# Moving the second batch's front into the first batch's attention and MLP, and new shares at the end of a Mamba scan

## The chip, the cores and the metric

The kernel is written in Bass for one Trainium2 chip and runs as one program on one core. The metric is the device time of one execution in microseconds (us), lower is better. Before the change, three timed runs gave a median of 503.82 us (499.47 to 504.32).

## The reference

For x of shape (2, 1024, 128), in float32, one block is computed per batch (cut to what matters here):

```python
xn = rmsnorm(x, norm_m_w)
x_ssm, z = split(xn @ in_proj_w.T)                       # 256 channels each
x_ssm = silu(causal_conv(x_ssm, conv_w) + conv_b)        # 4 taps
Bp, Cp, dt_raw = split(x_ssm @ x_proj_w.T)               # 16, 16, 1
delta = softplus(dt_raw @ dt_w.T + dt_b)
h_t = exp(delta_t * A) * h_(t-1) + delta_t * B_t * x_t   # 256 channels x 16 states, over 1024 steps
y = sum(h_t * C_t) + x_ssm * D_skip
h1 = x + (y * silu(z)) @ out_proj_w.T
h2 = h1 + causal_attention(rmsnorm(h1)) @ o_w.T          # 4 heads, 2 KV heads
h3 = h2 + (silu(xn3 @ gate_w.T) * (xn3 @ up_w.T)) @ down_w.T
s = layernorm(x + h3)
out = layernorm(s + gelu(s @ w1 + b1) @ w2 + b2)
```

## The kernel before, in words

Activations lie transposed, features on the 128 partitions and 1024 time steps along the free axis, in two chunks (c) of 512. All 8 PSUM banks are handed out by hand. Each engine has its own written-out program, and a semaphore joins every producer to its consumer; each engine works strictly in its written order, and so does SyncE (SP), which issues every DMA.

A batch has these stages, and the two batches (b) run one after the other:

- **Front.** `first_squares`, `meansq` and `rstd` give the inverse RMS of x (squares on ScalarE, a mean by matmul, Ln and Exp on ScalarE), `first_norm` the normed `xn_sb` (L737). TensorE projects and convolves (L1188, `conv` at L1073), VectorE's `convolve` and gates give `xs_sb`; then TensorE projects dt (L1091) and B, C (L1097), and ScalarE and VectorE form delta and delta times u (`delta_sb`, `du_sb`).
- **Scan.** 32 pairs k, a pair being one of 16 states in one of 2 chunks, for both halves (h) of the channels. ScalarE makes the decay (L563), VectorE scans (L889), and GpSimd (POOL) multiplies by a row of C (L415), which SP loads, spread over the partitions, from a DRAM copy (`rows`) that `store_rows` writes. TensorE adds the products up with an identity (`sums`, L1174), three pairs behind. A pair's input, the drive, is made in one of three ways: by VectorE from a row of B that TensorE spreads (`spread_b` L1103, `drive` L839); by GpSimd from a loaded row (`POOL_PAIRS`, L401); or by TensorE with a diagonal that ScalarE makes (`PE_PAIRS`, L1147, L528). The skip term (L1160), the output projection (L1182), the norm ahead of attention and q and k of chunk 0 lie inside the last pairs. `finish_y` (L845) multiplies the sum by the gate.
- **Attention.** Score tiles and their maxima (`scores` L1282, `head_max` L927) first, then transposed scores, Exp, values. Between the first tiles lie the rest of the output projection and the norm of chunk 1 (`squares`, `meansq`, `rstd`, `attention_norm` L914) and q, k and v of chunk 1.
- **MLPs.** A gated one, then the one of the second reference part: `mlp_first` (L1439), Gelu (L702), second layer (L1455, L1457) into banks 6 and 7, and the output's statistics and norm on VectorE (L1031 to L1042), with Ln and Exp on ScalarE (L711, L714). SP stores the output (L317).

At the end of batch 0, x of batch 1 is loaded, squared between the Gelus (L429), its mean squares follow the first MLP layer on TensorE, and its norm stands on VectorE ahead of the output's statistics; the projection and convolution of batch 1 stand behind the whole second layer. In DRAM and row loads, SP's order at the boundary is: x, the output's two halves, the rows of B and C of batch 1, then the loads of single rows.

In the names of rows, `ps` is PSUM, `crow_sb` and `brow_sb` are loaded rows of C and B, `hc_sb` is the product of state and C, and `e_sb`, `l_sb`, `du_sb`, `dt_sb`, `delta_sb` are reused under other names (`xn2_sb` in `e_sb`, `attn_sb` and `q_sb` in `l_sb`, `h1_sb` in `zs_sb`, `y_sb` in `dt_sb`, `s_sb` in `delta_sb`, `gelu_sb` in `crow_sb` and `pooldrive_sb`).

## Time and profile before

| | |
|---|---|
| three timed runs | 499.47, 503.82, 504.32 us |
| the profiled execution | 500.48 us, its span 498.7 us, 1.8 us around it |
| mean granted TensorE clock | 0.966 of full speed |
| TensorE matmul / weight load busy | 419.4 us (84%) / 210.4 us (42%) |
| VectorE busy | 358.6 us (72%) |
| ScalarE busy | 277.2 us (56%) |
| GpSimd busy | 211.2 us (42%) |
| DMA | 25.25 MB, 51 GB/s over the span |

The stages in the profiled execution: batch 0 has its front until about 32 us, its scan until 147, attention until 212 and the MLPs until 255; batch 1 its front from 252 to 275, its scan until 389, and the rest until 498.7. A busy share is a mean over stages in which different engines wait, and TensorE's is modelled at its ends, so a share says little about the bound of one stage. Times of rows are us from the span's start; in brackets stands the idle time of that engine just before, and who ended it.

### The profile page before, as it was taken

Reading aid. Unit: us, or ns where it says so; the run is one execution under the profiler, and the core shown is the slowest. Engines: PE = TensorE matmul, PEld = TensorE weight load, DVE = VectorE, ACT = ScalarE, POOL = GpSimd, SP = SyncE. Lnnn points to the kernel's source line nnn. Section 1 sums busy time; section 2 is a strip of 40 time slices with the busy share of each in tenths; the row PEclk is TensorE's granted clock in tenths of the full one; section 3 lists DMA queues with packets and bytes.
Section 4 is the critical chain, followed back from the end, with each engine's and each line's share of the span. In section 5 each row is a group of like instructions: output and inputs, shape, how many; then the busy total and the mean of one; then the engine's idle time right before and its main releaser. Section 6 shows DMA issues by size and latency. Waiting matters only on the chain. (4 is left out here: it accounts for less than half of the span.)

```text
span 498.7 us, 5758 instructions
## 1 busy us (share of the span) xinstructions
PE 419.4 (84%) x2062; PEld 210.4 (42%) x2062; DVE 358.6 (72%) x392; ACT 277.2 (56%) x520; POOL 211.2 (42%) x113
## 2 busy tenths in 40 slices
PE   3848699889997779889978578998999877997985
PEld 1314266546543332333643235555654343332345
DVE  3799989879856657564267999988887576574614
ACT  4654986766312337755746578768561132577370
POOL 3419899999810000001000698999994000000010
PEclk9987999989999999999999599998999999999998
DMA  6042233343100000001013222424320000000001
GB/s 250 0 131 73 76 89 85 95 114 109 43 1 1 0 3 0 1 0 42 1 43 73 94 78 74 110 75 116 111 85 0 1 0 1 1 1 1 0 1 42
DMA packets 12749, 25.25 MB, mean 51 GB/s; under 512 B 1584, under 2 KB 1584, under 8 KB 12592
## 3 DMA queue, kind: packets, MB, share of 16 engines
q1 hardware_dynamic: 12720, 24.88, 17.6%
q8 instruction: 16, 0.26, 0.2%
q14 instruction: 13, 0.11, 0.1%
HBM read 23.56 MB, written 1.31 MB: 50 GB/s over the span
## 5 line engine op out<-in xcount | busy, mean ns | idle before, releaser
L415 POOL TENSOR_TENSOR hc_sb<-state_sb,crow_sb 128x1024 f32<-128x1024 f32 x62 | 146.4, 2374 | 70.6 <-DVE state_sb L889 70.4
L1174 PE MATMUL ps<-hc_sb,c_sb 128*128 128x512 f32 x256 | 124.0, 617 | 6.6 <-DVE dt_sb L845 4.8
L420 POOL TENSOR_TENSOR delta_sb<-delta_sb,b_sb 128x512 f32<-128x512 f32 x4 | 4.2, 1040 | 189.8 <-DVE delta_sb L1022 189.8
L563 ACT ACTIVATE ps<-delta_sb,nega_sb 128x512 f32<-128x512 f32 x92 | 61.1, 683 | 29.2 <-DVE state_sb L889 22.2
L1174 PEld LDWEIGHTS ps<-hc_sb,c_sb 128*128 128x128 f32 x256 | 47.6, 196 | 55.1 <-issue 43.1
L889 DVE TENSOR_TENSOR_SCAN state_sb<-ps,drive_sb 128x512 f32<-128x512 f32 x44 | 51.1, 1205 | 2.4 <-ACT ps L563 2.3
L642 ACT ACTIVATE state_sb<-ps 128x512 f32<-128x512 f32 (+3 forms) x80 | 35.3, 530 | 19.8 <-PE ps L1331 16.0
L839 DVE TENSOR_TENSOR drive_sb<-du_sb,ps 128x1024 f32<-128x1024 f32 x32 | 39.0, 1219 | 6.2 <-PE ps L1103 4.5
L1147 PEld LDWEIGHTS ps<-diag_sb,dut_sb 128*128 128x128 f32 x288 | 37.0, 201 | 8.5 <-issue 8.3
L1147 PE MATMUL ps<-diag_sb,dut_sb 128*128 128x128 f32 x288 | 36.8, 283 | 0.0
L1103 PE MATMUL ps<-bc_sb,selbc_sb 96*128 96x512 bf16 x34 | 13.9, 410 | 25.5 <-DVE drive_sb L839 25.5
L563 ACT ACTIVATE drive_sb<-delta_sb,nega_sb 128x512 f32<-128x512 f32 x36 | 24.0, 714 | 20.3 <-DVE state_sb L889 20.3
L889 DVE TENSOR_TENSOR_SCAN state_sb<-drive_sb,carry_sb,ps 128x512 f32<-128x512 f32 x24 | 29.5, 1266 | 6.2 <-PE ps L1147 6.2
L401 POOL TENSOR_TENSOR pooldrive_sb<-du_sb,brow_sb 128x1024 f32<-128x1024 f32 x14 | 33.0, 2360 | 0.0
L1282 PE MATMUL ps<-delta_sb,l_sb 32*128 32x512 f32 (+3 forms) x192 | 22.3, 533 | 12.7 <-DVE negmax_sb L927 4.7
L1005 DVE TENSOR_TENSOR hc_sb<-hc_sb,state_sb 128x2048 f32<-128x2048 f32 (+3 forms) x14 | 25.7, 1835 | 7.4 <-ACT state_sb L642 7.2
L927 DVE TENSOR_REDUCE negmax_sb<-ps 128x4 f32<-128x512 f32 (+3 forms) x16 | 23.8, 1488 | 8.9 <-PE ps L1286 8.7
L1321 PE MATMUL ps<-l_sb,delta_sb 32*128 32x512 f32 (+3 forms) x192 | 24.9, 529 | 4.7 <-DVE farmax_sb L927 3.2
L927 DVE TENSOR_REDUCE farmax_sb<-ps 128x4 f32<-128x2048 f32 x8 | 18.3, 2292 | 12.7 <-PE ps L1282 12.7
L889 DVE TENSOR_TENSOR_SCAN state_sb<-ps,carry_sb,pooldrive_sb 128x512 f32<-128x512 f32 x20 | 24.5, 1264 | 3.5 <-ACT ps L563 3.5
L889 DVE TENSOR_TENSOR_SCAN state_sb<-ps,carry_sb,drive_sb 128x512 f32<-128x512 f32 x20 | 24.7, 1269 | 0.8 <-ACT ps L563 0.8
L1054 PE MATMUL ps<-sq_sb,c_sb 128*128 128x512 f32 x32 | 18.3, 669 | 7.3 <-ACT sq_sb L429 7.3
(184 smaller groups left out, 688.5 us busy)
## 6 DMA issues: line engine op xcount, KB each, us to landing
crow_sb<-rows SPq DMA_DIRECT2D x62, 256.0 KB, 3.3
brow_sb<-rows SPq DMA_DIRECT2D x14, 256.0 KB, 4.5
w_sb<-wts SPq DMA_DIRECT2D x1, 1365.0 KB, 8.6
x_sb<-x SPq DMA_DIRECT2D x2, 512.0 KB, 4.2
out<-out_sb SPq DMA_DIRECT2D x4, 256.0 KB, 2.1
state_sb<-convw SPq DMA_DIRECT2D x1, 512.0 KB, 6.3
c_sb<-cst SPq DMA_DIRECT2D x1, 337.0 KB, 5.1
w_sb<-wts SPq DMA_DIRECT2D x1, 314.5 KB, 5.5
```

The costliest lines, as they stand in the source:

```text
L401: nc.gpsimd.tensor_tensor(pooldrive_sb[:, slot:slot + 2, :], du_sb[:, p // NSTATE, :, :], twice(brow_sb[:, m % NBROW, :]), ALU.mult).then_ ...
L415: nc.gpsimd.tensor_tensor(hc_sb[:, slot:slot + 2, :], state_sb[:, st:st + 2, :], twice(crow_sb[:, k % NCROW, :]), ALU.mult).then_inc(S["hc ...
L563: nc.scalar.activation(decay(2 * k + h), delta_sb[:, c, h, :], ACT.Exp, scale=nega_sb[:, NSTATE * h + n:NSTATE * h + n + 1]).then_inc(S["d ...
L642: nc.scalar.activation(probs(v // 4)[:, h, q0:CT], bank(st_bank(v), q0, CT), ACT.Exp).then_inc(S["probs_ready"], 1)
L839: nc.vector.tensor_tensor(drive_sb[:, slot:slot + 2, :], du_sb[:, k // NSTATE, :, :], twice(bank(B_BANK)), ALU.mult).then_inc(S["drive_rea ...
L889: nc.vector.tensor_tensor_scan(state_sb[:, i % NST, :], decay(i), d, first, ALU.mult, ALU.add).then_inc(S["state_ready"], 1)
L927: nc.vector.tensor_reduce(to, banks(UNIT_BANK[w], HEADS)[:, :, 0:k1 - k0], AX.X, ALU.max, negate=True).then_inc(S["headmax_ready"], 1)
L1005: nc.vector.tensor_tensor(probsum_sb[:, :, q0:CT], probsum_sb[:, :, q0:CT], probs, ALU.add).then_inc(S["probsum_ready"], 1)
L1147: last = mm(bank(PE_DRIVE_BANK + h, t * 128, (t + 1) * 128), dut_sb[:, t, h * 128:(h + 1) * 128], diag_sb[:, m % 2, t, :], start=True, sto ...
L1174: mm(bank(Y_BANK + h), C("ident"), hc_sb[:, (2 * k + h) % NHC, :], start=(k % NSTATE == 0), stop=(k % NSTATE == NSTATE - 1)).then_inc(S["h ...
L1282: last = mm(bank(k + h, 0, k1 - k0), q_sb[rows, i * 128:(i + 1) * 128], k_sb[rows, k0:k1], start=True, stop=not diagonal)
L1321: mm(bank(st_bank(v), q0, CT), k_sb[rows, j * 128:(j + 1) * 128], q_sb[rows, at], start=True, stop=False)
```

## The change

Four parts.

1. **x of batch 1 is normed inside batch 0's attention.** SP loads x a second time into `du_sb` during pair 20 of the scan, ScalarE squares it at pair 28, TensorE's two mean squares go between the first score tiles (into bank 6), ScalarE's Ln and Exp around its norm of chunk 1, and VectorE's two products between its score maxima. `s_sb` moves to `dut_sb`, since its place is in use.
2. **Batch 1's projection, convolution and gates stand inside batch 0's last MLP**: on TensorE ahead of the second layer's half 0 (`front_conv`), on VectorE and ScalarE behind the Gelus.
3. **The output's second half and its statistics stand inside batch 1's front**: the second layer's half 1 (`mlp_second`) behind the projections of dt, B and C, its statistics between drives 0 and 1, and its norm behind scan 0. Its bank is now 2. SP's order is as before. In batch 1 the last convolution comes behind the spread for pair 1, and `transpose_b(0)` moves from pair 1 to pair 6 in both batches.
4. **The scan's end, in both batches.** Pair 28 goes to GpSimd, pairs 27 and 29 from TensorE to VectorE. The skip term of chunk 1 moves from pair 27 to 24, the norm's steps a pair earlier, q and k too; the sums lag two pairs at the end, and the last two pairs are summed by halves, so that the first half of y is whole earlier.

```diff
-POOL_PAIRS = (4, 7, 16, 18, 22, 26, 30)
-PE_PAIRS = (11, 13, 15, 19, 21, 23, 25, 27, 29)
+POOL_PAIRS = (4, 7, 16, 18, 22, 26, 28, 30)
+PE_PAIRS = (11, 13, 15, 19, 21, 23, 25)
...
@@ SyncE, in the loop over k
+                    if k == 20 and b + 1 < BATCH:
...
+                        sp.dma_start(xnext_sb.rearrange("p a t -> p (a t)"),
+                                     x[:, (b + 1) * SEQ:(b + 2) * SEQ]).then_inc(xnext_loaded, 16)
@@ ScalarE, before and in the loop over k
+                if b > 0:
+                    out_rstd(turns(b - 1), 0)
                 absolute(0)
...
                     if k == 0:
+                        if b > 0:
+                            out_rstd(turns(b - 1), 1)
                         act.preload_act_table_set("exp_and_others")
                         tanh_x(2)
...
-                    if k == 27:
+                    if k == 26:
                         rstd(count, 2, 0, bank(MEANSQ[2]))
+                    if k == 28 and b + 1 < BATCH:
+                        act.wait_ge(xnext_loaded, 16 * b + 16)
+                        for c in range(NC):
+                            nc.scalar.activation(xstat_sb[:, c, :], xnext_sb[:, c, :],
+                                                 ACT.Square).then_inc(S["xsquare_ready"], 1)
@@ ScalarE, attention
+                if b + 1 < BATCH:
+                    next_rstd(0)
                 act.wait_ge(S["h1_ready"], count("h1_ready", 2))
                 squares(h1_sb[:, CT:], 3)
+                if b + 1 < BATCH:
+                    next_rstd(1)
                 rstd(count, 3, 0)
@@ VectorE
                 drive(0)
+                if b > 0:
+                    out_stats(turns(b - 1), 1)
                 for k in range(NPAIR):
...
+                    if k == 0 and b > 0:
+                        out_norm(turns(b - 1), b - 1, 1)
@@ TensorE, ahead of the scan
+                if b > 0:
+                    mlp_second(turns(b - 1), 1)
                 conv(2)
-                conv(3)
+                if b == 0:
+                    conv(3)
@@ TensorE, in the loop over k
-                    if k >= 3:
+                    if 3 <= k < NPAIR - 1:
                         sums(k - 3)
-                    if k in (8, 27):
+                    if k >= NPAIR - 2:
+                        sums(k - 2)
+                    if k in (8, 24):
                         skip(k // NSTATE)
...
+                sum_half(NPAIR - 2, 0)
+                sum_half(NPAIR - 1, 0)
+                sum_half(NPAIR - 2, 1)
+                sum_half(NPAIR - 1, 1)
@@ TensorE, attention and the last MLP
                 out_proj(1)
+                if b + 1 < BATCH:
+                    next_meansq(0)
                 scores(1)
                 meansq(count, 3)
                 scores(2)
+                if b + 1 < BATCH:
+                    next_meansq(1)
                 scores(3)
...
+                if b + 1 < BATCH:
+                    front_conv(turns(b + 1))
+                    mlp_second(count, 0)
```

The order of the instructions, at three places. First TensorE at the boundary of the batches, before and after. `L1439`/`L1542` is the MLP's first layer, `sq_sb` a mean square, `win_sb` and `wconv_sb` batch 1's projection and convolution, `crow_sb` and `pooldrive_sb` the second layer's halves 0 and 1 (four such groups of two rows each), `wdt_sb` and `wbc_sb` the projections of dt and of B and C.

```order
L1054 MATMUL ps<-sq_sb,c_sb 128x512
L1439 MATMUL ps<-delta_sb,w_sb 128x512 x7
L1054 MATMUL ps<-sq_sb,c_sb 128x512 x2
L1455 MATMUL ps<-w_sb,crow_sb 128x128 x4
L1457 MATMUL ps<-c_sb,delta_sb 128x128
...
L1455 MATMUL ps<-w_sb,pooldrive_sb 128x128 x4
L1457 MATMUL ps<-c_sb,delta_sb 128x128
L1188 MATMUL ps<-xn_sb,win_sb 128x512
L1073 MATMUL ps<-xn_sb,wconv_sb 128x512 x4
L1091 MATMUL ps<-xs_sb,wdt_sb 128x512 x2
L1097 MATMUL ps<-xs_sb,wbc_sb 96x512 x2
L1073 MATMUL ps<-xn_sb,wconv_sb 128x512 x8
```

```order
L1542 MATMUL ps<-delta_sb,w_sb 128x512 x7
L1123 MATMUL ps<-xn_sb,win_sb 128x512
L1126 MATMUL ps<-xn_sb,wconv_sb 128x512 x4
L1136 MATMUL ps<-w_sb,crow_sb 128x128 x4
L1138 MATMUL ps<-c_sb,dut_sb 128x128
...
L1171 MATMUL ps<-xs_sb,wdt_sb 128x512 x2
L1177 MATMUL ps<-xs_sb,wbc_sb 96x512 x2
L1136 MATMUL ps<-w_sb,pooldrive_sb 128x128 x4
L1138 MATMUL ps<-c_sb,dut_sb 128x128
...
L1153 MATMUL ps<-xn_sb,wconv_sb 128x512 x4
L1183 MATMUL ps<-bc_sb,selbc_sb 128x512 x2
L1153 MATMUL ps<-xn_sb,wconv_sb 128x512 x4
```

The front's five matmuls moved ahead of the second layer, the mean squares are gone, and half 1 stands behind the projections; the last convolution (the second `x4` of `L1153`) stands behind the spreads for pairs 0 and 1.

Second, TensorE at the start of batch 0's attention, from the output projection of chunk 1 (`dt_sb`) to k of chunk 1 (`wk_sb`). `L1282`/`L1379` are score tiles, `maskb` their masks, `sq_sb` the norm's mean square.

```order
L1182 MATMUL ps<-dt_sb,wout_sb 128x512 x2
L1282 MATMUL ps<-delta_sb,l_sb 128x256 x4
L1286 MATMUL ps<-maskb,identb 128x128 x4
L1054 MATMUL ps<-sq_sb,c_sb 128x512
L1282 MATMUL ps<-delta_sb,l_sb 128x384 x4
L1286 MATMUL ps<-maskb,identb 128x128 x4
L1282 MATMUL ps<-delta_sb,l_sb 128x512 x4
L1286 MATMUL ps<-maskb,identb 128x128 x4
L1202 MATMUL ps<-e_sb,wq_sb 128x512
L1208 MATMUL ps<-e_sb,wk_sb 128x512
```

```order
L1265 MATMUL ps<-dt_sb,wout_sb 128x512 x2
L1350 MATMUL ps<-e_sb,c_sb 128x512
L1379 MATMUL ps<-delta_sb,l_sb 128x256 x4
L1383 MATMUL ps<-maskb,identb 128x128 x4
L1115 MATMUL ps<-sq_sb,c_sb 128x512
L1379 MATMUL ps<-delta_sb,l_sb 128x384 x4
L1383 MATMUL ps<-maskb,identb 128x128 x4
L1350 MATMUL ps<-e_sb,c_sb 128x512
L1379 MATMUL ps<-delta_sb,l_sb 128x512 x4
L1383 MATMUL ps<-maskb,identb 128x128 x4
L1285 MATMUL ps<-e_sb,wq_sb 128x512
L1291 MATMUL ps<-e_sb,wk_sb 128x512
```

The two rows of `L1350`, mean squares of batch 1's x, are new; the norm's own stands between them as before.

Third, VectorE at the end of a scan, from the scan of pair 25. `state_sb` rows are scans (those with `pooldrive_sb` of a GpSimd pair, those that read `drive_sb` first and `ps` last of a PE pair), `L839`/`L904` are drives, `e_sb` is the norm.

```order
L889 SCALAR_TENSOR_TENSOR state_sb<-drive_sb,carry_sb,ps 128x512 x2
L889 SCALAR_TENSOR_TENSOR state_sb<-ps,carry_sb,pooldrive_sb 128x512 x2
L839 TENSOR_TENSOR drive_sb<-du_sb,ps 128x1024
L889 SCALAR_TENSOR_TENSOR state_sb<-drive_sb,carry_sb,ps 128x512 x2
L889 SCALAR_TENSOR_TENSOR state_sb<-ps,carry_sb,drive_sb 128x512 x2
L909 TENSOR_TENSOR e_sb<-zs_sb,ps 128x512
L889 SCALAR_TENSOR_TENSOR state_sb<-drive_sb,carry_sb,ps 128x512 x2
L839 TENSOR_TENSOR drive_sb<-du_sb,ps 128x1024
L889 SCALAR_TENSOR_TENSOR state_sb<-ps,carry_sb,pooldrive_sb 128x512 x2
L889 SCALAR_TENSOR_TENSOR state_sb<-ps,carry_sb,drive_sb 128x512
```

```order
L956 SCALAR_TENSOR_TENSOR state_sb<-drive_sb,carry_sb,ps 128x512 x2
L904 TENSOR_TENSOR drive_sb<-du_sb,ps 128x1024
L956 SCALAR_TENSOR_TENSOR state_sb<-ps,carry_sb,pooldrive_sb 128x512 x2
L956 SCALAR_TENSOR_TENSOR state_sb<-ps,carry_sb,drive_sb 128x512 x2
L978 TENSOR_TENSOR e_sb<-zs_sb,ps 128x512
L904 TENSOR_TENSOR drive_sb<-du_sb,ps 128x1024
L956 SCALAR_TENSOR_TENSOR state_sb<-ps,carry_sb,pooldrive_sb 128x512 x2
L956 SCALAR_TENSOR_TENSOR state_sb<-ps,carry_sb,drive_sb 128x512 x2
L904 TENSOR_TENSOR drive_sb<-du_sb,ps 128x1024
L956 SCALAR_TENSOR_TENSOR state_sb<-ps,carry_sb,pooldrive_sb 128x512 x2
L956 SCALAR_TENSOR_TENSOR state_sb<-ps,carry_sb,drive_sb 128x512
```

Ahead of the last pair there are three drives instead of two, no scan reads a drive of TensorE's after pair 25, and the first drive (for pair 27) stands ahead of the scan of pair 26.

## Rows read from the trace of the kernel before

**Rows 1.** The profile page, TensorE's granted clock over the span in 40 equal slices.
```profile
PEclk9987999989999999999999599998999999999998
```

**Rows 2.** Busy time of each engine in two stretches of the second scan.
```profile
325.00:340.00 15.00, 14.09 (x64) 8.47 (x63) 13.12 (x14) 10.19 (x21) 15.00 (x7) 1.00 0.28 80
...
373.00:389.00 16.00, 16.00 (x51) 7.87 (x49) 10.58 (x10) 2.38 (x4) 7.10 (x4) 1.00 0.00 0
```

**Rows 3.** Timeline of the batch boundary: TensorE, and ScalarE's first wait for it.
```profile
241.42 1.88 PE L1054 MATMUL ps<-sq_sb,c_sb 128*128 128x512 f32 x4
...
243.13 1.05 PE L1455 MATMUL ps<-w_sb,crow_sb 128*128 128x128 f32 x8
...
252.06 1.02 PE L1188 MATMUL ps<-xn_sb,win_sb 128*128 128x512 f32 x2
...
252.93 3.60 PE L1073 MATMUL ps<-xn_sb,wconv_sb 128*128 128x512 f32 x8
...
259.36 3.54 PE L1091 MATMUL ps<-xs_sb,wdt_sb 128*128 128x512 f32 x4 [2.83 <-DVE xs_sb L762]
...
262.94 1.45 ACT L489 ACTIVATE l_sb<-ps,w_sb 128x512 f32<-128x512 f32 x2 [2.35 <-PE ps L1091]
```

**Rows 4.** The same stretch, VectorE.
```profile
247.80 0.89 DVE L1031 BATCH_NORM_STATS2 stats_sb<-ps 128x6 f32<-128x128 f32 x4 [0.32 <-PE ps L1457]
...
249.72 1.36 DVE L1042 TENSOR_SCALAR out_sb<-ps,mv_sb,rs_sb 128x128 f32<-128x128 f32 x4 [0.60 <-ACT rs_sb L714]
...
259.31 0.69 DVE L806 SCALAR_TENSOR_TENSOR xs_sb<-l_sb,e_sb 128x512 f32<-128x512 f32 x1
...
274.34 1.22 DVE L839 TENSOR_TENSOR drive_sb<-du_sb,ps 128x1024 f32<-128x1024 f32 x1 [0.48 <-PE ps L1103]
...
275.48 2.33 DVE L889 TENSOR_TENSOR_SCAN state_sb<-ps,drive_sb 128x512 f32<-128x512 f32 x2
```

**Rows 5.** DMA issues at the start of the second scan.
```profile
crow_sb<-rows SPq DMA_DIRECT2D x5, 256.0 KB, 5.4
```

**Rows 6.** Timeline of the second scan: SyncE, GpSimd, and a wait of TensorE.
```profile
267.23 0.33 SPq L303 DMA_DIRECT2D rows<-bcrest_sb  x1
...
268.86 0.33 SPq L285 DMA_DIRECT2D crow_sb<-rows  x1
...
277.88 2.35 POOL L415 TENSOR_TENSOR hc_sb<-state_sb,crow_sb 128x1024 f32<-128x1024 f32 x1 [40.28 <-DVE state_sb L889]
...
307.49 2.35 POOL L372 TENSOR_TENSOR du_sb<-du_sb,e_sb 128x1024 f32<-128x1024 f32 x1
...
331.21 1.98 PE L1174 MATMUL ps<-hc_sb,c_sb 128*128 128x512 f32 x4 [0.91 <-POOL hc_sb L415]
```

**Rows 7.** Timeline of the start of the first attention: ScalarE and VectorE.
```profile
150.34 0.63 ACT L429 ACTIVATE sq_sb<-zs_sb 128x512 f32<-128x512 f32 x1 [9.98 <-DVE zs_sb L850]
...
152.19 0.69 ACT L434 ACTIVATE log_sb<-ps,eps_sb 128x512 f32<-128x512 f32 x1 [1.22 <-PE ps L1054]
...
155.04 0.68 DVE L914 TENSOR_TENSOR e_sb<-zs_sb,rstd_sb 128x512 f32<-128x512 f32 x1
...
156.69 2.29 DVE L927 TENSOR_REDUCE negmax_sb<-ps 128x4 f32<-128x2048 f32 x1 [0.97 <-PE ps L1286]
```

**Rows 8.** Timeline of the end of the first scan.
```profile
123.95 1.22 DVE L839 TENSOR_TENSOR drive_sb<-du_sb,ps 128x1024 f32<-128x1024 f32 x1 [0.29 <-PE ps L1103]
...
131.98 2.45 DVE L889 TENSOR_TENSOR_SCAN state_sb<-drive_sb,carry_sb,ps 128x512 f32<-128x512 f32 x2 [1.51 <-PE ps L1147]
...
139.79 7.03 PE L1174 MATMUL ps<-hc_sb,c_sb 128*128 128x512 f32 x16
...
142.03 0.69 DVE L859 TENSOR_TENSOR hc_sb<-state_sb,ps 128x512 f32<-128x512 f32 x1
...
146.00 0.69 DVE L845 TENSOR_TENSOR dt_sb<-zs_sb,ps 128x512 f32<-128x512 f32 x1 [3.28 <-PE ps L1174]
...
146.85 0.69 DVE L845 TENSOR_TENSOR dt_sb<-zs_sb,ps 128x512 f32<-128x512 f32 x1 [0.17 <-PE ps L1174]
```

275 lines of the change are left out of this document (163 added, 112 removed).

## The prediction

> **What bounds the kernel now.** I read the page first, then the busy time by stretch, then the timeline at the three places that the change touches, and last the DMA issues. The work runs one stage after another (front of a batch, scan, attention, MLP), and each stage has its own limit, so the page's shares decide nothing; what counts is what each wait at a seam waits for.
>
> In the middle of a scan GpSimd is the engine without a gap, 15.00 us of 15.00; at the scan's end it is TensorE, 16.00 of 16.00, while VectorE is busy for 10.58 [rows 2]. At the seam of the batches the next batch's chain is serial. TensorE finishes the MLP's first layer at 241.42, spends 1.7 us on two mean-square products and then (252.06 - 243.13) / 2 = 4.47 us on each half of the second layer, runs the next batch's first projection and convolution from 252.06 to 256.53, waits for VectorE's gates, and projects dt; ScalarE gets dt at 262.94 [rows 3]. VectorE does the output's statistics and norms in that time (247.80, 249.72), and its last gate ends at 260.00 [rows 4]. The scan of pair 0 starts at 275.48 [rows 4].
>
> **The boundary, step by step.** The profiled execution took 500.48 us for a span of 498.7; all differences below are added to 500.48. The changed kernel puts the front's projection and convolution where the mean squares stood: 241.42 + 4.47 = 245.9. VectorE, idle there now, convolves and gates beside the half 0 of the second layer: before, the last gate ended 260.00 - 256.53 = 3.5 us after the convolution's end [rows 3, 4], so at 249.4 at the latest, and TensorE is busy with half 0 until 245.9 + 4.47 = 250.4. The gates cost nothing. Then dt is projected without a wait.
>
> The four passes took 3.54 us at 259.36, after a wait of 2.83 us, and eight passes took 3.60 us at 252.93 [rows 3]: 0.89 against 0.45 each. The page has one slice at 5 of 10, the 23rd (274 to 287 us), 1.2 GHz, in which TensorE mostly waits for VectorE's first drives [rows 1]. The Trainium skill, "TensorE: Matmul & The Clock Gate", Part 1, has the array's clock set by how busy it has been, with 1.2 GHz after idling. By that rule the dt passes come out fast, as no wait is left ahead of them, and the sums that wait for the late rows of C (below) come out slow; the trace agrees with it in both places of before.
>
> With no wait ahead I take the fast rate: 250.4 + 4 x 0.45 = 252.2 instead of 262.94, **10.7 us earlier** (at the slow rate 8.9). ScalarE's and VectorE's chain to the first drive has the same links as before. The output's norm of half 0 (1.36 us) and its statistics stand in VectorE's wait for dt, so they are free. From there things are lost again:
> - The first spread of B stands behind the second half of the MLP layer and one convolution: 252.2 + 1.8 (B and C projection) + 4.47 + 3.60 = 262.1, plus 0.4 for the spread and its way to VectorE. The drive of pair 1 started at 274.34, that of pair 0 1.22 + 0.48 before it, at 272.64 [rows 4]; now 262.3. Left: 10.3.
> - Statistics of half 1, 0.89 + 0.43 = 1.32 us (247.80 to 249.72, less the 0.60 of waiting [rows 4]), stand between drive 0 and drive 1, where 0.48 us were idle: 0.8 lost. Left: 9.5.
> - The norm of half 1, 1.36 us, stands between scan 0 and drive 2 on a full VectorE. Left: **8.1 us** at scan 1.
>
> **What is late next: the rows of C and B.** SyncE issues in order. Ahead of batch 1's store of the rows stands the store of output half 1, and it waits for the norm that I have just put behind scan 0: 275.48 + 2.33 - 9.5 + 1.36 = 269.7. Before, this store was long done. Two issues, 1.63 us for the rows to reach DRAM (267.23 to 268.86 [rows 6]) and about 0.3 behind the output's bytes give 272.0 for the first load of C. A load lands 5.4 us later in this burst of six [rows 5], the first of them perhaps 3.5: I take 4.5, so GpSimd's first product starts at 276.5 instead of 277.88 - 8.1 = 269.8 [rows 6]. Behind it wait all of GpSimd's work, TensorE's sums in order, and behind those dt and B/C of the second half.
>
> GpSimd has eleven operations of 2.35 us up to the step at 307.49, where its gapless stretch begins: 25.9 us in 29.6, so 3.7 us of slack [rows 6]. It gets there at 276.5 + 25.9 = 302.4, 5.1 us earlier than before instead of 8.1. TensorE waits for a product of GpSimd in mid scan already (0.91 us at 331.21 [rows 6]), so this lateness reaches the scan. I take **5.0 us** for the boundary. Ends: 8.1, if the slack elsewhere swallows it; 3.0, if the last rows land at 5.4 and more, and TensorE, idle until then, runs the sums and the two projections behind them at 0.89 a pass.
>
> **Start of the first attention.** Four mean-square passes, their Ln and Exp and two squares move here from the MLP; where they came from they were beside the GELUs and in the boundary sum above. The squares hide at pair 28, the two products of VectorE in its waits between the score maxima. The rest is in line with the path. ScalarE squares h1 at 150.34 after 9.98 us of idleness [rows 7], but now it stands behind Ln and Exp of the next batch, which wait for a product put after the out projection. That projection ends with the release of VectorE's addition, 0.7 ahead of the squares, so at 149.6; two passes 0.9, Ln 0.69, Exp as long as the squares, 0.63, and 0.1 of handing over: 151.9, **1.6 us late**. Then Ln of its own norm, which would come at 152.19 + 1.6 = 153.8 [rows 7], has to stand behind the second Ln and Exp, whose product follows the scores of tile 2: 153.8 + 1.3 (eight passes of 384 columns and the mask, an estimate) + 1.1 = 156.2, plus twice Ln and Exp, 2.7 = 158.9. VectorE's norm, 155.04, comes at 159.0. It was not the last thing before the maxima of tile 3 (156.69 [rows 7]): those start at 159.7, 3.0 late, and q, k and v, which need the norm, 3.3 late. From there TensorE, VectorE and ScalarE hand each tile on in a ring. Cost: **3.3 us**, in batch 0 alone; ends 1.5 (a slack that I don't see) and 4.
>
> **The scan's end, in each batch.** Two PE pairs go (27, 29), 28 goes to GpSimd, 27 and 29 to VectorE. TensorE loses two drives and gains a spread, and it no longer has eight passes of sums after the last product: 142.03 + 0.69 = 142.72, then 3.28 us of waiting, and the second half of y ends at 147.54 [rows 8]; sixteen passes take 7.03. VectorE gets one drive more (+1.2) and saves its waits for the PE drives and spreads (0.29 and 1.51 [rows 8], and an estimated 0.6 of smaller ones: -2.4). But the spread for pair 27 stands behind the skip product (four passes, 1.8 us), which moved from pair 27 to 24, so VectorE waits some 1.8 us for it, and the Ln and Exp of the norm, now in front of the decays of pair 27, wait for a mean square that is 2 us later in the same queue: 1.2 by my walk. Last product: 142.72 + 1.2 - 2.4 + 1.8 + 1.2 = 144.5. Behind it one half of a sum, 1.15 us, and the product of y: 146.3 instead of 147.54. **1.25 us per batch**, 2.5 in all; ends -1 and +3 a batch. GpSimd's extra 2.35 us fits: its last product would come at about 141.6, ahead of VectorE's.
>
> Sum: 500.48 - 5.0 - 2.5 + 3.3 = **496.3**, a ratio of 0.992. The three timed runs are 499.47, 503.82 and 504.32, and with the profiled one their mean is 502.0, so the profiled one is on the low side; 502.0 x 0.992 = **498**.
>
> **Rivals.**
> A. The rows of C come late but nobody misses them, and the scan's end gives its full 3 us. For it: VectorE, not GpSimd, looks full in the scan's first third. Against it: GpSimd's 15.00 of 15.00 later [rows 2]. 500.48 - 8.1 - 5 + 3.3 = 490.7, or 492 at the mean level.
> B. Slower: the queue of TensorE decides the scan's end. Sums that wait for a late GpSimd hold the spread for pair 27, VectorE stands, and with the extra 2.35 us on GpSimd this repeats at 29 and 31. It decides once the wait ahead of drive 27 is over 4.5 us instead of 1.8. At 5 us of waiting more in each batch, with the attention's 3.3 and the boundary cut to 3: 500.48 + 2 x (5 - 1.25) + 3.3 - 3 = 508, or 510. Against it: the sums of TensorE lag GpSimd there by a pair already, so they seldom wait.
> C. The front moves and gives nothing, as the slow loads cost what it gains: 500.48 - 3 - 0 + 3.3 = 500.8, or 502. It is the low end of my own sum.
>
> **How the numbers follow.** A measurement of this kernel can tell about 1% from no change. My sum 0.45 (497 to 500), A with cases towards it 0.33, C 0.12, B 0.10. Faster by over 1% needs a gain of 5 us; my sum has 4.2, so a third of its weight would be lost to noise in either direction. Faster 0.40, same 0.50, slower 0.10. The range runs from A to the median of before: 491 to 504.
>
> **What would show it.** Right: dt at ScalarE some 10.7 us earlier behind the first MLP layer; four passes of dt in 1.8 us; SyncE's row store waiting for the output norm, and GpSimd's first product of batch 1 about 9 us after scan 0 begins instead of 2.4; the norm in the first attention about 4 us later after the out projection; a wait of about 1.8 us ahead of drive 27, and under 4 us from the last product to the end of y (before 4.8). Wrong: GpSimd's gapless stretch in batch 1 starting 8 us early, or the score maxima of tile 3 not late.

## The result, and the profile after

The changed kernel took 498.78 us (median; 496.03 to 503.11) against 502.42 for the kernel before (499.47 to 505.87), timed together: a ratio of 0.9937, with a 95% interval of 0.9915 to 0.9959. Its profiled execution took 497.08 us for a span of 495.3, against 500.48 and 498.7. A second set of timed runs, made with the experiments, gave 0.9934 [0.9909, 0.996]. Ratios leave out executions over 1.5% above the fastest of their kernel: none of the changed kernel, 7 of 29 of the kernel before in the second set, and of the experiments one of twelve in e8 and two of six in e2, with which e2's 0.9849 would be 0.991 by the medians. The forecast was 498.0 and 0.992. The total is near; of the three terms in it one, the scans' ends, was far off.

Both traces can be cut into eight stretches, at points that the program has in either version: **start** to VectorE's addition ahead of scan 24; **scan end**, to the end of y; **attention start**, to VectorE's norm of half 1; **attention and MLP**, to the start of VectorE's last MLP norm (half 1); **boundary**, to GpSimd's step on dt, which is its twelfth operation in batch 1 ([rows 6], the row at 307.49); **mid scan**, to the addition ahead of scan 24 of batch 1; **scan end**; **tail**. Each number is the difference of two start times in the timeline (for y, the start of the second product plus its 0.69 us).

| us | start | scan end 0 | att. start | att., MLP | boundary | mid scan | scan end 1 | tail | span |
|---|---|---|---|---|---|---|---|---|---|
| before | 115.94 | 31.60 | 7.50 | 80.76 | 71.69 | 50.76 | 31.60 | 108.85 | 498.7 |
| after | 116.14 | 31.41 | 10.74 | 80.16 | 65.72 | 50.78 | 31.42 | 108.93 | 495.3 |
| difference | +0.20 | -0.19 | +3.24 | -0.60 | -5.97 | +0.02 | -0.18 | +0.08 | -3.4 |

So the boundary gave 5.97 us (I had 5.0), the attention took 2.64 (3.3), and the scan's ends gave 0.37 together (2.5).

**The boundary.** The page's row of TensorE's granted clock, which answers to [rows 1], still has one slice at 5, the 23rd:

```profile
PEclk9976999989999999999999599998999999999998
```

The timeline of the boundary in the changed kernel; it answers to [rows 3] and [rows 4]:

```profile
240.56 3.67 PE L1542 MATMUL ps<-delta_sb,w_sb 128*128 128x512 f32 x8 [0.96 <-ACT crow_sb L743]
...
244.07 1.02 PE L1123 MATMUL ps<-xn_sb,win_sb 128*128 128x512 f32 x2
...
248.37 1.05 PE L1136 MATMUL ps<-w_sb,crow_sb 128*128 128x128 f32 x8
...
250.44 0.68 DVE L798 SCALAR_TENSOR_TENSOR xs_sb<-l_sb,e_sb 128x512 f32<-128x512 f32 x1
...
252.83 1.88 PE L1171 MATMUL ps<-xs_sb,wdt_sb 128*128 128x512 f32 x4
...
254.82 1.43 ACT L514 ACTIVATE l_sb<-ps,w_sb 128x512 f32<-128x512 f32 x2
...
264.85 1.22 DVE L904 TENSOR_TENSOR drive_sb<-du_sb,ps 128x1024 f32<-128x1024 f32 x1 [0.46 <-PE ps L1183]
...
268.31 2.33 DVE L956 TENSOR_TENSOR_SCAN state_sb<-ps,drive_sb 128x512 f32<-128x512 f32 x2
270.56 1.34 DVE L818 TENSOR_SCALAR out_sb<-ps,mv_sb,rs_sb 128x128 f32<-128x128 f32 x4
...
272.95 2.33 DVE L956 TENSOR_TENSOR_SCAN state_sb<-ps,drive_sb 128x512 f32<-128x512 f32 x2
```

The last gate ends at 251.1, inside the half of the second layer (248.37 to 252.83), and dt's four passes stand right behind it without a wait and take 1.88 us instead of 3.54. ScalarE gets dt at 254.82 instead of 262.94. The MLP's end came 2.65 us later than before (238.45 - 235.80), so against the MLP dt is 8.12 + 2.65 = 10.77 us early, scan 0 (275.48 before) 9.8, and scan 1 (279.05 before) 8.75. The granted clock was 1.00 from 252.00 to 254.70 us, the upper level of 2.4 GHz; in the kernel before, behind the wait of 2.83 us, it was 0.54 from 259.30 to 262.90. That a busy array gets 2.4 GHz and one that has idled 1.2 is what the Trainium skill, "TensorE: Matmul & The Clock Gate", Part 1, says, and the traces agree.

SyncE and GpSimd in the changed kernel, and TensorE's first sums, which answer to [rows 6]:

```profile
256.33 15.93 SPq L327 DMA_DIRECT2D out<-out_sb  x2
272.31 0.43 SPq L307 DMA_DIRECT2D rows<-bcrest_sb  x1
274.36 0.33 SPq L289 DMA_DIRECT2D crow_sb<-rows  x1
...
278.25 2.35 POOL L427 TENSOR_TENSOR hc_sb<-state_sb,crow_sb 128x1024 f32<-128x1024 f32 x1 [37.99 <-DVE state_sb L956]
280.56 2.36 POOL L413 TENSOR_TENSOR pooldrive_sb<-du_sb,brow_sb 128x1024 f32<-128x1024 f32 x1
282.86 6.99 POOL L427 TENSOR_TENSOR hc_sb<-state_sb,crow_sb 128x1024 f32<-128x1024 f32 x3
289.81 2.36 POOL L413 TENSOR_TENSOR pooldrive_sb<-du_sb,brow_sb 128x1024 f32<-128x1024 f32 x1
292.13 12.08 POOL L427 TENSOR_TENSOR hc_sb<-state_sb,crow_sb 128x1024 f32<-128x1024 f32 x5
304.17 2.35 POOL L382 TENSOR_TENSOR du_sb<-du_sb,e_sb 128x1024 f32<-128x1024 f32 x1
```
```profile
280.65 3.53 PE L1253 MATMUL ps<-hc_sb,c_sb 128*128 128x512 f32 x4 [3.00 <-POOL hc_sb L427]
284.02 1.88 PE L1171 MATMUL ps<-xs_sb,wdt_sb 128*128 128x512 f32 x4
```

The row 256.33 spans both output stores; the second is issued at about 271.9, behind the output norm of 270.56, and the row store follows it at 272.31. GpSimd's first product starts at 278.25, 9.9 us behind scan 0 (2.4 before); the profile names VectorE as its releaser, whose state had been there for 7.6 us. It was the row of C: in four other executions with the same order of loads (e6, e2, e4 and e8 below) the profile names the load `crow_sb<-rows` as the releaser of this product. From there GpSimd works without a gap to its step on dt, 25.92 us for eleven operations, where it took 29.61 in the kernel before with waits in between. So in this profile the end of the boundary hangs on the moment of the first product alone.

Four passes of the first sums take 3.53 us, at a granted clock of 0.50 from 274 to 282 us. The late rows did not bring that: in the kernel before, four passes took as long with the rows in time, behind waits for VectorE's drives (3.18 and 1.53 us).

```profile
283.55 3.55 PE L1174 MATMUL ps<-hc_sb,c_sb 128*128 128x512 f32 x4
```

**The attention.** ScalarE and VectorE, for [rows 7]:

```profile
150.49 0.69 ACT L662 ACTIVATE e_sb<-ps,eps_sb 128x512 f32<-128x512 f32 x1 [9.12 <-PE ps L1350]
...
151.75 0.61 ACT L441 ACTIVATE sq_sb<-zs_sb 128x512 f32<-128x512 f32 x1
155.68 0.69 ACT L662 ACTIVATE e_sb<-ps,eps_sb 128x512 f32<-128x512 f32 x1 [3.32 <-PE ps L1350]
...
156.93 0.67 ACT L446 ACTIVATE log_sb<-ps,eps_sb 128x512 f32<-128x512 f32 x1
```
```profile
158.29 0.69 DVE L983 TENSOR_TENSOR e_sb<-zs_sb,rstd_sb 128x512 f32<-128x512 f32 x1 [1.77 <-ACT rstd_sb L449]
158.90 2.28 DVE L996 TENSOR_REDUCE negmax_sb<-ps 128x4 f32<-128x2048 f32 x1
```

The next batch's Ln (L662) stands ahead of the square and of this norm's own Ln (L446). The norm is 3.25 us late, the maxima of tile 3 only 2.2, as the 0.97 us of waiting in front of them is gone.

**The scan's end.** VectorE, then GpSimd and TensorE, for [rows 8]:

```profile
123.30 1.22 DVE L904 TENSOR_TENSOR drive_sb<-du_sb,ps 128x1024 f32<-128x1024 f32 x1 [1.79 <-PE ps L1183]
...
128.03 2.46 DVE L956 TENSOR_TENSOR_SCAN state_sb<-ps,carry_sb,drive_sb 128x512 f32<-128x512 f32 x2 [1.15 <-ACT ps L587]
...
143.97 0.69 DVE L924 TENSOR_TENSOR hc_sb<-state_sb,ps 128x512 f32<-128x512 f32 x1
145.15 0.69 DVE L910 TENSOR_TENSOR dt_sb<-zs_sb,ps 128x512 f32<-128x512 f32 x1 [0.49 <-PE ps L1253]
146.86 0.69 DVE L910 TENSOR_TENSOR dt_sb<-zs_sb,ps 128x512 f32<-128x512 f32 x1 [1.03 <-PE ps L1253]
```
```profile
140.73 2.35 POOL L427 TENSOR_TENSOR hc_sb<-state_sb,crow_sb 128x1024 f32<-128x1024 f32 x1 [1.36 <-DVE state_sb L956]
```
```profile
143.13 3.70 PE L1253 MATMUL ps<-hc_sb,c_sb 128*128 128x512 f32 x8 [0.76 <-POOL hc_sb L427]
```

VectorE's two waits (1.79 and 1.15) and its last product (144.66) came within 0.2 us of the forecast. But y ends at 147.55, not at 146.3. GpSimd's product of pair 30 starts only when scan 30 is done, 140.73, and ends at 143.08; TensorE waits for it and then has all four half-sums, eight passes or 3.70 us, ahead of the last y.

### The profile page after: what moved, and what is told of

It reads as the page before. It is cut to its first block and busy times, and to the rows that moved or that the text cites. A ratio compares the mean times of both kernels' runs of the same rounds, so it can differ in the third digit from the quotient of the medians.

```text
span 495.3 us, 5627 instructions
## 1 busy us (share of the span) xinstructions
PE 411.6 (83%) x2000; PEld 200.6 (40%) x2000; DVE 362.5 (73%) x394; ACT 271.7 (55%) x503; POOL 215.5 (44%) x115
## 3 DMA queue, kind: packets, MB, share of 16 engines
HBM read 24.61 MB, written 1.31 MB: 52 GB/s over the span
## 5 line engine op out<-in xcount | busy, mean ns | idle before, releaser
L587 ACT ACTIVATE ps<-delta_sb,nega_sb 128x512 f32<-128x512 f32 x100 | 66.8, 684 | 40.5 <-DVE state_sb L956 33.5
L432 POOL TENSOR_TENSOR dut_sb<-delta_sb,b_sb 128x512 f32<-128x512 f32 x4 | 4.2, 1038 | 187.6 <-DVE delta_sb L1098 187.6
L904 DVE TENSOR_TENSOR drive_sb<-du_sb,ps 128x1024 f32<-128x1024 f32 x34 | 41.4, 1217 | 9.8 <-PE ps L1183 8.1
L413 POOL TENSOR_TENSOR pooldrive_sb<-du_sb,brow_sb 128x1024 f32<-128x1024 f32 x16 | 37.7, 2357 | 0.0
L1227 PEld LDWEIGHTS ps<-diag_sb,dut_sb 128*128 128x128 f32 x224 | 29.5, 205 | 6.8 <-issue 6.5
L1379 PE MATMUL ps<-delta_sb,l_sb 32*128 32x512 f32 (+3 forms) x192 | 22.3, 533 | 11.8 <-DVE negmax_sb L996 3.8
L956 DVE TENSOR_TENSOR_SCAN state_sb<-ps,carry_sb,pooldrive_sb 128x512 f32<-128x512 f32 x24 | 29.4, 1265 | 3.5 <-ACT ps L587 3.5
L956 DVE TENSOR_TENSOR_SCAN state_sb<-ps,carry_sb,drive_sb 128x512 f32<-128x512 f32 x24 | 29.6, 1265 | 2.3 <-ACT ps L587 2.3
L1227 PE MATMUL ps<-diag_sb,dut_sb 128*128 128x128 f32 x224 | 29.3, 287 | 0.0
L587 ACT ACTIVATE drive_sb<-delta_sb,nega_sb 128x512 f32<-128x512 f32 x28 | 18.6, 713 | 8.4 <-DVE state_sb L956 8.4
L446 ACT ACTIVATE log_sb<-ps,eps_sb 128x512 f32<-128x512 f32 x14 | 9.7, 689 | 22.9 <-PE ps L1115 22.9
```

What stands on the lines that cost most here:

```text
L413: nc.gpsimd.tensor_tensor(pooldrive_sb[:, slot:slot + 2, :], du_sb[:, p // NSTATE, :, :], twice(brow_sb[:, m % NBROW, :]), ALU.mult).then_ ...
L587: nc.scalar.activation(decay(2 * k + h), delta_sb[:, c, h, :], ACT.Exp, scale=nega_sb[:, NSTATE * h + n:NSTATE * h + n + 1]).then_inc(S["d ...
L904: nc.vector.tensor_tensor(drive_sb[:, slot:slot + 2, :], du_sb[:, k // NSTATE, :, :], twice(bank(B_BANK)), ALU.mult).then_inc(S["drive_rea ...
L956: nc.vector.tensor_tensor_scan(state_sb[:, i % NST, :], decay(i), d, first, ALU.mult, ALU.add).then_inc(S["state_ready"], 1)
L1227: last = mm(bank(PE_DRIVE_BANK + h, t * 128, (t + 1) * 128), dut_sb[:, t, h * 128:(h + 1) * 128], diag_sb[:, m % 2, t, :], start=True, sto ...
L1379: last = mm(bank(k + h, 0, k1 - k0), q_sb[rows, i * 128:(i + 1) * 128], k_sb[rows, k0:k1], start=True, stop=not diagonal)
```

## The experiments

All ratios are to the kernel before, in runs taken together with it. The stretches of each profile:

| us | start | scan end 0 | att. start | att., MLP | boundary | mid scan | scan end 1 | tail | span | ratio, 95% interval |
|---|---|---|---|---|---|---|---|---|---|---|
| after | 116.14 | 31.41 | 10.74 | 80.16 | 65.72 | 50.78 | 31.42 | 108.93 | 495.3 | 0.9937 [0.9915, 0.9959] |
| e6, after again | 118.81 | 31.42 | 10.74 | 80.16 | 65.88 | 49.14 | 31.42 | 108.93 | 496.5 | 0.9934 [0.9909, 0.996] |
| e1, rows first | 117.22 | 31.43 | 10.73 | 80.15 | 62.92 | 49.13 | 31.42 | 108.90 | 491.9 | 0.983 [0.9798, 0.9862] |
| e2, norm first | 116.75 | 31.42 | 7.50 | 82.34 | 66.20 | 50.56 | 31.42 | 108.91 | 495.1 | 0.9849 [0.98, 0.9898] |
| e3, halves | 118.17 | 30.42 | 10.74 | 81.73 | 65.65 | 50.59 | 30.43 | 108.87 | 496.6 | 0.9904 [0.9868, 0.994] |
| e4, old scan end | 116.12 | 31.61 | 10.74 | 80.16 | 66.85 | 50.58 | 31.60 | 110.54 | 498.2 | 0.9961 [0.9933, 0.999] |
| e7, scan end alone | 116.24 | 31.42 | 7.50 | 80.75 | 71.45 | 50.81 | 31.42 | 108.91 | 498.5 | 1.0006 [0.998, 1.0031] |
| e8, kept busy | 118.37 | 31.41 | 10.73 | 80.16 | 66.15 | 52.22 | 31.43 | 108.93 | 499.4 | 0.9935 [0.9907, 0.9963] |
| e5, all three | 118.55 | 30.43 | 7.50 | 80.75 | 62.92 | 49.17 | 30.42 | 110.46 | 490.2 | 0.9761 [0.9728, 0.9794] |
| e10, e5 again | 116.95 | 30.42 | 7.51 | 80.74 | 62.93 | 49.16 | 30.43 | 110.46 | 488.6 | 0.9741 [0.9714, 0.9768] |
| e9, first y earlier | 115.15 | 30.55 | 7.51 | 80.74 | 62.92 | 47.96 | 30.55 | 110.62 | 486.0 | 0.971 [0.9673, 0.9748] |

Scan end and attention start repeat to 0.02 us wherever the code is the same. The start varies by up to 2.7 us. Attention and MLP, mid scan and tail have two values or more, mostly 1.6 us apart, for the same instructions. In most of them that goes with TensorE's clock, below; e4's mid scan is long (50.58) at a granted 1.00 throughout, and why is open. So an edit is judged by its own stretch, and its total by the timed runs.

### e1: the row store ahead of the output store

```diff
                 store_rows(0)
                 for k in range(NPAIR - 1):
+                    if k == 4 and b > 0:
+                        store_out(b - 1, 1)
...
-                for c in range(NC):
-                    sp.wait_ge(S["out_ready"], NC * b + c + 1)
-                    sp.dma_start(out[:, b * QT + 4 * c:b * QT + 4 * c + 4, :],
-                                 out_sb[:, 4 * c:4 * c + 4, :]).then_inc(out_free, 16)
+                store_out(b, 0)
+                if b + 1 == BATCH:
+                    store_out(b, 1)
```

> The changed kernel with one difference: SyncE issues the store of output half 1 of the first batch behind the row store and the loads for pairs 0 to 3 of the second batch, instead of ahead of them. Theory (the row store stands behind the output store and GpSimd is late for that): GpSimd's first product of batch 1 starts at the end of scan 0, about 270.7 instead of 278.25 us; the scan of pair 1 starts as in the changed kernel (272.95), and GpSimd reaches its step on dt at 272.95 + 28.4 (the distance in the kernel before) = 301.4 instead of 304.17, so the span is 2.8 us shorter, 492.5 instead of 495.3 (ratio to the kernel before about 0.988). Rival (my rival A: the rows come late and nobody misses them): the first product moves as above, the step at 304.17 and the span of 495.3 stay.

The timelines of SyncE and of GpSimd in e1:

```profile
260.17 0.32 SPq L307 DMA_DIRECT2D rows<-bcrest_sb  x1
261.79 0.33 SPq L289 DMA_DIRECT2D crow_sb<-rows  x1
...
273.01 0.34 SPq L311 DMA_DIRECT2D out<-out_sb  x1
```
```profile
271.80 2.35 POOL L433 TENSOR_TENSOR hc_sb<-state_sb,crow_sb 128x1024 f32<-128x1024 f32 x1 [30.47 <-DVE state_sb L962]
...
302.45 2.35 POOL L388 TENSOR_TENSOR du_sb<-du_sb,e_sb 128x1024 f32<-128x1024 f32 x1
```

The row store goes out 12.1 us earlier (13.2 with the 1.08 us by which this execution was late before the boundary), the first product follows scan 0 (269.39) after 2.4 us as in the kernel before, and the boundary takes 62.92 us instead of 65.72: 2.80 us, the number expected. The rival, that nobody misses the rows, falls. The mid scan is another 1.65 us shorter. The edit isn't needed for that, as e6, without it, has the same 49.14. But the four profiles with this edit (e1, e5, e10, e9) all have 49.17 or less, and of the eight without it, the kernel before included, e6 alone has; the others have 50.56 and more. The timed runs also put e1 further below the changed kernel, by 1.1% or about 5 us (with 95% intervals of 1.6 us on e1's side and 1.1 on the other), than the stretch of 2.8. So the edit may make the longer mid scan rarer, which no run here shows directly. TensorE's first sums are as slow as in the changed kernel, though the rows are in time:

```profile
278.52 3.62 PE L1259 MATMUL ps<-hc_sb,c_sb 128*128 128x512 f32 x4
```

From the row store to the first load is 1.62 us here, 2.05 in the changed kernel, where 256 KB of output went out just ahead of it. By the Trainium skill, "DMA: Bandwidth & Descriptors", Queues, rings and completion order, each DMA engine takes the descriptors of a ring in their order, so the rows would stand behind these bytes; the 0.4 us are in keeping with that. The larger part, 12 us, was SyncE itself waiting.

### e2: the attention's norm ahead of the next batch's statistics

```diff
+                act.wait_ge(S["h1_ready"], count("h1_ready", 2))
+                squares(h1_sb[:, CT:], 3)
+                rstd(count, 3, 0)
                 if b + 1 < BATCH:
                     next_rstd(0)
-                act.wait_ge(S["h1_ready"], count("h1_ready", 2))
-                squares(h1_sb[:, CT:], 3)
+                store_q(1)
                 if b + 1 < BATCH:
                     next_rstd(1)
-                rstd(count, 3, 0)
-                store_q(1)
...
-                if b + 1 < BATCH:
-                    next_meansq(0)
                 scores(1)
                 meansq(count, 3)
                 scores(2)
                 if b + 1 < BATCH:
+                    next_meansq(0)
                     next_meansq(1)
                 scores(3)
+                q_proj(1)
...
```

> The changed kernel with the next batch's statistics moved off the attention norm's way: ScalarE does its own square, Ln and Exp first and the next batch's two pairs of Ln and Exp behind them (one beside q's projection, one behind the store of q), and TensorE does the two mean squares one behind the other after the scores of tile 2, in banks 6 and 7. Theory (the loss of 2.65 us at the first attention is these instructions in line with the norm, nothing else): the norm of half 1 starts at 155.0 instead of 158.29 us, the end of batch 0's first MLP layer comes at 237.9 instead of 240.56, and the span is 492.6 instead of 495.3 (ratio about 0.988). Rival (the lateness is then passed on to the store of q and of the values, which now wait for the second Ln and Exp): the norm is early, but the scores of tile 4 gain only 1.3, and the span is about 494.

The diff is cut; the two mean squares also go to two banks, 6 and 7, instead of one. The norm starts 7.50 us behind y, as in the kernel before: the whole loss is the order of these instructions. VectorE's timeline in e2:

```profile
155.67 0.68 DVE L983 TENSOR_TENSOR e_sb<-zs_sb,rstd_sb 128x512 f32<-128x512 f32 x1
```

In this execution the clock fell in the attention (granted 0.72 over 6 us from 178.17), so the stretch behind the norm came out at 82.34 and the end of the MLP gained 1.06 us only. e5 and e10, with the same edit and no such fall, have 80.75, the number of the kernel before. So the gain is 3.24 - 0.59 = 2.65 us, as expected, and the rival, that the lateness is passed on, falls.

### e3: GpSimd's last product in halves

```diff
+                    if k == NPAIR - 2:
+                        for h in range(NH):
+                            pool.wait_ge(S["state_ready"], count("state_ready", 2 * k + h + 1))
+                            nc.gpsimd.tensor_tensor(hc_sb[:, slot + h, :], state_sb[:, st + h, :],
+                                                    crow_sb[:, k % NCROW, :], ALU.mult).then_inc(S["hc_ready"], 1)
+                        continue
...
-                sum_half(NPAIR - 2, 0)
-                sum_half(NPAIR - 1, 0)
-                sum_half(NPAIR - 2, 1)
-                sum_half(NPAIR - 1, 1)
+                sums(NPAIR - 2)
+                sums(NPAIR - 1)
```

> The changed kernel with GpSimd's last product of each batch (pair 30) done in two halves of 512 columns, each behind its own half of the scan, and TensorE's four last sums in the order 30, 30, 31, 31. Theory (y's end hangs on GpSimd's product of pair 30 and the four half-sums behind it, 3.70 us, not on VectorE's last product): the product's second half ends at 141.9 instead of 143.08, three half-sums are done before the last product of VectorE ends at 144.66, and the second half of y ends at 144.7 + 1.0 + 0.7 = 146.4 instead of 147.55; 1.15 us in each batch, span 493.0 (ratio about 0.989). Rival (VectorE's chain and TensorE's queue decide it, GpSimd doesn't): y ends at 147.5 and the span stays at 495.3.

GpSimd, TensorE and VectorE at the end of scan 0 in e3; everything before is 2.03 us later than in the changed kernel, by the start:

```profile
141.67 2.49 POOL L431 TENSOR_TENSOR hc_sb<-state_sb,crow_sb 128x512 f32<-128x512 f32 x2 [0.28 <-PE ps L1260]
```
```profile
142.51 5.35 PE L1260 MATMUL ps<-hc_sb,c_sb 128*128 128x512 f32 x12
```
```profile
146.00 0.69 DVE L931 TENSOR_TENSOR hc_sb<-state_sb,ps 128x512 f32<-128x512 f32 x1
...
147.90 0.69 DVE L917 TENSOR_TENSOR dt_sb<-zs_sb,ps 128x512 f32<-128x512 f32 x1 [0.21 <-PE ps L1260]
```

Two halves take 2.49 us against 2.35 for the whole, but the first begins while the second half of the scan runs. TensorE's twelve passes have no gap, and y ends 1.90 us behind VectorE's last product instead of 2.89. Each scan's end takes 30.42 us instead of 31.41, 0.99 less (1.15 expected; the passes have no gap now and set the end themselves). Against the kernel before it is 1.18, nearly the 1.25 us that I had forecast for the change without this edit. The edit does two things, as the four half-sums also go back to the order 30, 30, 31, 31; what each gives by itself isn't shown.

### e4 and e7: the scan's end undone, and alone

e4 puts the old tables and places back into the changed kernel; e7 puts the new ones into the kernel before:

```diff
-POOL_PAIRS = (4, 7, 16, 18, 22, 26, 28, 30)
-PE_PAIRS = (11, 13, 15, 19, 21, 23, 25)
+POOL_PAIRS = (4, 7, 16, 18, 22, 26, 30)
+PE_PAIRS = (11, 13, 15, 19, 21, 23, 25, 27, 29)
```

> The changed kernel with the scan's end as in the kernel before: pairs 27 and 29 on TensorE, pair 28 on VectorE, skip product, norm, stores of q and k and the order of the last sums as there. Theory from the trace of after (the new end gives nothing, since what VectorE loses TensorE saves): y of batch 0 ends at 147.5, that of batch 1 within 0.3 us of 386.4, the span is 495.3 to 495.6. The prediction as made: each batch 1.25 us later, span 497.8.

> The kernel before with the new shares and order at the scan's end and nothing else of the change. Theory (VectorE loses what TensorE saves, y hangs on GpSimd's product of pair 30): from VectorE's addition of x to the first half of the scan's output (ahead of scan 24) to the end of y 31.41 us instead of 31.60 in each batch, span 498.3 (ratio 0.999). The prediction as made: 1.25 us less in each batch, 30.35 us, span 496.2 (ratio 0.995).

Scan ends of 31.61 and 31.60 us with the old order, 31.42 and 31.42 with the new: 0.19 us a batch in both directions, and a ratio of 1.0006 [0.998, 1.0031] for the new end alone. My 1.25 us falls twice. The span of e4, 498.2, missed both numbers named for it, but the 2.9 us above the first profile are no evidence for the forecast: 1.61 us of them lie in the tail, where the granted clock was 0.72 over 6 us, and 1.13 in the boundary. Of the profiles with late rows this is the only one in which GpSimd had a gap before its step on dt, 1.24 us for a scan of VectorE:

```profile
296.93 2.77 DVE L867 TENSOR_SCALAR du_sb<-e_sb 128x1024 f32<-128x1024 f32 x1
...
303.16 2.37 POOL L427 TENSOR_TENSOR hc_sb<-state_sb,crow_sb 128x1024 f32<-128x1024 f32 x1 [1.24 <-DVE state_sb L956]
```

TensorE's clock alone doesn't make that gap: in e2 drive 6 waited as long (2.15 us against 2.21 here) and GpSimd had none. VectorE's `du_sb<-e_sb` took 0.73 us there and 2.77 here, which the last section comes back to.

### e6: the changed kernel again

> The changed kernel itself, for a second profile on the same chip as the other runs. In its first profile dt's projection of half 1, the step of TensorE behind the first sums that waited for GpSimd, ran its four passes in 1.88 us; in two of the variants that have the same wait it took 2.95 and 3.19 us, and VectorE's drive 6 then waited 2.2 us instead of 0.5. Theory (the late rows leave TensorE idle, it comes back at its low clock, and when the full clock returns varies between executions by more than a microsecond): either 1.88 us and a wait of 0.5 again, or about 3 us and a wait of 2.2, with the span 1.1 to 1.6 us longer behind it; ratio 0.994 in the timed runs. Rival (the slower passes belong to the edits of those variants): 1.88 us and 0.5 again.

TensorE's timeline in e6, for the fence of 280.65 above, and VectorE's:

```profile
283.47 3.78 PE L1253 MATMUL ps<-hc_sb,c_sb 128*128 128x512 f32 x4 [3.14 <-POOL hc_sb L427]
287.04 2.65 PE L1171 MATMUL ps<-xs_sb,wdt_sb 128*128 128x512 f32 x4
```
```profile
289.95 1.22 DVE L904 TENSOR_TENSOR drive_sb<-du_sb,ps 128x1024 f32<-128x1024 f32 x1 [1.64 <-PE ps L1183]
```

Neither of the two values that I had named, but between them: dt's projection took 2.65 us and drive 6 waited 1.64 (0.53 in the first profile). The code is the same, so the slower passes don't belong to the edits of e2 (2.95) and e4 (3.19). The rival, that they do, falls. But the boundary was only 0.16 us longer than in the first profile; the expected 1.1 to 1.6 us did not come. GpSimd's rows say why:

```profile
281.07 2.35 POOL L427 TENSOR_TENSOR hc_sb<-state_sb,crow_sb 128x1024 f32<-128x1024 f32 x1 [38.14 <-DMA crow_sb<-rows]
```

From this product to the step on dt it is 25.94 us, again without a gap, and 25.91 to 25.96 in e2, e3 and e8. TensorE's slower passes don't show in that stretch. The 0.16 us (e6) and 0.48 (e2) by which the boundary is longer are, to 0.02, those by which the first product starts later behind the MLP's norm: 39.80 us in the first profile, 39.94 in e6, 40.29 in e2. In mid scan the two profiles of this kernel differ by 1.64 us. Busy time by stretch, 36 us behind GpSimd's step on dt, first the changed kernel, then e6 (TensorE, its weight loads, VectorE, ScalarE, GpSimd, granted clock, DMA share, GB/s):

```profile
340.17:344.17 4.00, 3.33 (x10) 1.76 (x9) 3.56 (x4) 3.35 (x8) 4.00 (x3) 0.71 0.59 125
```
```profile
343.01:347.01 4.00, 3.33 (x20) 2.20 (x19) 4.00 (x5) 3.33 (x8) 4.00 (x3) 1.00 0.46 124
```

TensorE is busy for the same 3.33 us, but does ten instructions in it at a granted 0.71 and twenty at 1.00. Ahead of both stand the same waits, 1.80 and 0.67 us, for VectorE's products of the first y. In the same place the clock was 0.60 to 0.74 in the kernel before, e2, e3 and e7, with a mid scan of 50.56 to 50.81, and 1.00 in e1, e5 and e10, with 49.13 to 49.17.

### e8: TensorE kept busy while it waits

```diff
+                    if k in (1, 3) and b > 0:
+                        pe.wait_ge(S["bcrest_ready"], count("bcrest_ready", 1))
+                        pe.wait_ge(S["dtpre_ready"], count("dtpre_ready", 2))
+                        for i in range(4 if k == 1 else 3):
+                            mm(bank(Y_BANK + 1), C("ident"), xn_sb[:, DCONV - 1:DCONV - 1 + CT], start=True, stop=True)
```

> The changed kernel with work added: in batch 1 TensorE multiplies the identity by the normed input into the free bank of y, eight passes behind the spread of pair 3 and six behind that of pair 5, where it otherwise waits 3.6 us for VectorE and 3.0 us for GpSimd's first product; the results are overwritten by the first sum. Theory (the granted clock falls because TensorE is idle there): the first two half-sums take 1.88 us instead of 3.53, dt's projection 1.88 in every execution, VectorE's drive 6 waits less than 0.3 us, and the span is 0.5 us below the first profile of the changed kernel and 1.6 to 2 below an execution with a late clock. Rival (the clock is low there for another reason, or the added passes themselves get in the way): the two half-sums stay at 3.5 us or start up to 2 us later, and the span is 495.3 or more.

TensorE in e8:

```profile
284.70 1.88 PE L1253 MATMUL ps<-hc_sb,c_sb 128*128 128x512 f32 x4
286.42 1.88 PE L1171 MATMUL ps<-xs_sb,wdt_sb 128*128 128x512 f32 x4
```

Both at the full rate, so it is the waiting that lowers the clock here. The ratio is that of the changed kernel, 0.9935: nothing gained. In the boundary nothing could be: GpSimd went from its first product (280.90) to the step on dt in 25.96 us without a gap, as with the slow passes, and the 66.15 us come from that product starting 40.20 us behind the MLP's norm. The added passes also got in the way: the product ended at 283.25 and the sums began 1.45 us later, and drive 6 waited 0.61 us, not under 0.3. The clock fell later instead, ahead of the step (0.71 over the 4 us from 302.82) and in mid scan (0.57 over the 4 us from 346), which took 52.22 us. The first half of each theory held: the cause of the clock, and that the passes get in the way.

### e5 and e10: the three edits together

> The three edits together: output store behind the first rows, the attention norm ahead of the next batch's statistics, GpSimd's product of pair 30 in halves. Theory (three separate losses at three places, which add): against the changed kernel 4.45 us between the end of batch 0's MLP norm and scan 24 of batch 1 (as measured for the first edit alone), 2.65 at the attention, 1.0 at each scan's end; span 495.3 - 4.45 - 2.65 - 2.0 = 486.2, ratio to the kernel before about 0.974. Rival (what one edit gains is taken back at the next seam, or by TensorE's clock where it now waits): span 489 or more, ratio 0.98.

> The kernel with the three edits itself, for a second profile and beside the run above. Theory (the three gains are fixed stretches of the program, the rest of the difference between profiles is TensorE's clock at the start, in the attention and behind the first y): from VectorE's addition to the end of y 30.43 us in both batches, the attention's norm 7.50 us behind it, GpSimd's step on dt 62.92 us behind the MLP's norm, as in its first profile; the stretches in between either as there or 1.6 us off. Rival (these gains vary as the rest does): differences of over 0.2 us in the three. Ratio to the kernel before 0.976 again.

In both profiles the three stretches are those of the single edits to 0.01 us: scan ends 30.42 and 30.43, attention start 7.50, boundary 62.92. They add: 2.80 + 2.65 + 1.98 = 7.4 us against the changed kernel. The expected 4.45 for the first edit had 1.65 us of mid scan in it, which e6 has without that edit; both profiles here have them too. From 495.3 - 7.4 = 487.9 the mid scan (-1.61), the start (+2.41) and the tail (+1.53) of e5 make 490.2, the span. The expected 486.2 left out that start and tail vary. The ratios are 0.9761 and 0.9741.

### e9: the first y ahead of scan 19

```diff
                     for h in range(NH):
                         i = 2 * k + h
+                        if k == 19:
+                            finish_y(0, h)
...
-                        if k == 19:
-                            finish_y(0, h)
```

> All three edits as before, and VectorE multiplies each half of the first half's y ahead of its half of scan 19 instead of behind it. In the changed kernel TensorE waits 1.80 and 0.67 us for these two products, and in some executions its granted clock falls to 0.71 behind that, which costs 1.65 us before scan 24 (50.78 us instead of 49.14 from GpSimd's step on dt to VectorE's addition). Theory (the wait for y starts the fall): TensorE waits under 1.2 us in all, the clock stays at 1.00, the distance is 49.1 in batch 1; timed runs up to 0.3% below those of the three edits without it. Rival (the clock falls there in some executions whatever that wait is, or VectorE now waits itself): the distance is 50.8 in some executions or 49.5 and more in all, and the timed runs are the same.

TensorE in e9; its waits are 0.63 and 0.68 us instead of 1.80 and 0.67:

```profile
331.27 1.10 PE L1266 MATMUL ps<-hc_sb,c_sb 128*128 128x512 f32 x2 [0.63 <-DVE dt_sb L923]
333.05 1.10 PE L1266 MATMUL ps<-hc_sb,c_sb 128*128 128x512 f32 x2 [0.68 <-DVE dt_sb L923]
```

Together 1.31 us, a little over the 1.2 named. The mid scan takes 47.96 us, 1.20 less than in e5 and e10 (49.17 and 49.16), which had no fall of the clock there either. So the gain is the wait itself, which stood in TensorE's way and which I had not counted, and whether the edit keeps the clock up stays open. The ends of the scans take 0.12 more. Beside e10, in the same runs, 0.971 [0.9673, 0.9748] against 0.9741 [0.9714, 0.9768]: the lower of the two, with intervals that overlap. It is the fastest version tried, 487.81 us against 502.47; that it is faster than e10 the timed runs leave open.

## Why the prediction came out as it did

**dt 10.7 us earlier, 10.3 at drive 0, 9.5 at scan 0, 8.1 at scan 1.** Measured against the MLP's end: 10.8, 10.4, 9.8 and 8.75. (At drive 0 the forecast slipped by 0.2: 262.1 + 0.4 is 262.5, which leaves 10.1.) The full rate of dt's passes, for which I had argued from [rows 1] and [rows 3], was there (1.88 us).

**The rows of C late.** Right in place and mechanism: the row store stood behind the output store, GpSimd's first product came 9.9 us behind scan 0, and e1 shows what that cost. I had 8.1 - 5.0 = 3.1 us for it; it was 2.80, and the boundary without it would have given 8.77. So the term was 5.97 us instead of 5.0. The sum had the first product at 276.5, and 25.9 us behind it without a gap. The 25.9 came as forecast; the product came at 278.25 - 2.65 = 275.6, 0.9 early, because the first load left 0.3 us sooner (271.7 for 272.0) and its row was there after 3.9 us, not 4.5. The lower end that I kept was the low clock behind the late rows. The low clock is there, but no more than in the kernel before (3.53 against 3.55 us for the first sums), and no profile shows that it held up GpSimd's step by itself.

**The attention, 3.3 us.** Mechanism right (e2 takes it away whole), the size 0.65 too large. I had the norm 4.0 late and the maxima 3.0, which leaves 1.0 of slack; they were 3.25 and 2.2 late. I had put the second Ln and Exp of the next batch behind an estimated 1.3 us of scores, and they came sooner (155.68 instead of 156.2). The norm followed at 158.29 instead of 159.0.

**The scan's end, 1.25 us a batch: this step failed.** It was 0.19. VectorE's side was right to 0.2 us. The sentence that failed is "Behind it one half of a sum, 1.15 us, and the product of y", with the one that GpSimd's last product "would come at about 141.6, ahead of VectorE's". It does end ahead of VectorE's last one (143.08 against 144.66), but only 1.6 us ahead, and behind it TensorE has four half-sums, 3.70 us, so the last is not the only one left. I had counted GpSimd's load, its extra 2.35 us, and not the chain: scan 30, then a product of 1024 columns that needs both halves of it, then the sums. e3 breaks that chain and gets 0.99. The sign that I had named, under 4 us from the last product to the end of y, held with 2.89 us all the same: it could not tell the forecast's 1.8 from what came.

**Rivals.** A (nobody misses the rows) falls with e1; its sum took 5 us for the scans' ends where its words, 3 us at each, make 6. B (TensorE's queue ahead of drive 27): the wait was 1.79 us, as forecast, far from the 4.5 from which it would decide. C (nothing gained) falls with the ratio's interval, which lies under 1, and with the boundary's 5.97 us where it had 3; its 0 for the scans' ends was nearer to the measured 0.37 than my 2.5.

**The sum** was 4.2 us gained in the profiled execution; it was 3.4. Boundary +1.0 and attention +0.65 over my terms, the scan's ends -2.1 under, and 0.3 in the stretches that I had taken as fixed. The total is as near as it is because misses of opposite sign cancel, and that is luck.

## What to carry to other kernels

When work is moved into a gap, follow each thing it issues into the queues that it joins: here an output store of no urgency held the row store, and behind that GpSimd and TensorE, and moving two lines on SyncE was worth almost half as much as the whole move of the front. At the end of a chain ask what is serial behind the last input of each engine, not whether that input comes before another engine's; here a product cut to the width of what feeds it, with the sums in a new order, was worth 0.99 us a batch, and the new shares of the work 0.19. Before paying for a faster engine, see whether another one works without a gap behind it: here TensorE's rate behind the first sums made no difference, as GpSimd had no slack left. Compare profiles by stretches between fixed events: here the stretches that an edit touches repeat to 0.02 us, while the spans of one and the same kernel are 1.2 us apart.

## What the runs showed of the hardware

- TensorE's granted clock falls to 1.2 GHz in some executions and not in others, at the same place of the same program and behind the same waits. In mid scan, behind waits of 1.80 and 0.67 us, the first profile of the changed kernel had granted 0.71 and took 1.64 us longer than the second, with 1.00. In the attention the stretch was 1.6 us longer in e2 and e3 (batch 0) and in e4, e5 and e10 (batch 1; granted 0.72 over the 6 us that begin 6 us behind y), and 1.7 in e9 (granted 0.74 there).
- Behind the first sums, dt's four passes took 1.88, 2.65, 2.95, 2.99 and 3.19 us in five executions with the late rows (after, e6, e2, e3, e4), 1.88 in the kernel before and 2.81 in e1 with the rows in time. The Trainium skill, "TensorE: Matmul & The Clock Gate", Part 1, says that the point where the clock rises varies between runs of one kernel; the traces agree.
- VectorE's `du_sb<-e_sb` (`TENSOR_SCALAR`, 128x1024) took 0.67 us in the six profiles with the rows in time, where GpSimd was waiting when it started. In those with late rows it fell beside GpSimd's products, and took 2.00 us (after), 1.04 (e6), 0.73 (e2), 0.69 (e3), 2.77 (e4) and 2.28 (e8). In after, e4 and e8 it ended 0.55 us behind the end of one of GpSimd's products, and the product after that took 2.82 to 2.85 us instead of 2.35. So it seems to have waited for GpSimd's product to end; no run changed just this.
- The time to scan 24 of the first batch was between 116.12 and 118.81 us in the changed kernel and its variants, e9 left out, with the same code up to there. Its cause is open.
- GpSimd's product of 128x1024 took 2.35 us, two of 128x512 took 2.49 together: cutting it costs 0.14 us.
